# Moving the feed-forward weights' preparation one head later, and its sums into spare score columns

## The chip, the cores and the metric

The kernel runs on all 8 NeuronCores of one Trainium2 chip, as one program with different data on each core. The metric is the device time of the slowest core in microseconds (us), as the median of several executions. The profile is of one execution; its numbers below are those of core 0, the slowest (the page's own core).

## The reference, cut to what matters

A pre-norm transformer block on `x` of 4 x 1024 x 256, in fp32: attention with 16 heads of 128, then a gated feed-forward layer with quantised weights, both with a residual.

```python
x = x + attn(layernorm(x), W_K, W_Q, W_V, W_O)     # causal softmax, 16 heads
x = x + ffn(layernorm(x), w1, w2, w3)

def quantize(w):                                    # to -1, 0, 1
    gamma = mean(abs(w))
    return clip(round(w / (gamma + 1e-8)), -1, 1)
def ffn(x, w1, w2, w3):
    x1, x2 = x @ quantize(w1).T, x @ quantize(w2).T
    return (sigmoid(x1) * x2) @ quantize(w3).T
```

The three feed-forward weights hold 704 x 256 numbers each. Only the mean of their absolute values and the quantised numbers are needed, and neither depends on `x`: this work can be done at any time before the feed-forward layer begins.

## The kernel before, in words

Each core takes one of the 4 sequences and every second query row of it: 512 queries in 4 tiles of 128, against all keys up to the diagonal. Every fp32 product is split: each operand is kept as a rounded part ("hi") and a rest ("lo"), and a product is three matmuls (hi x hi, hi x lo, lo x hi), on TensorE (PE). For each result in PSUM, ScalarE (ACT) writes the hi part and VectorE (DVE) then the lo part; for the transposed probabilities the lo part is made on GpSimd (POOL).

**The order of work.** Each engine walks through a list of steps `(kind, head, i)` written out by hand: `PE_BEFORE`, then `PE_HEAD` for the turns t = 2 to 14, then `PE_AFTER`, and the same for ACT and DVE. A turn of PE does, for head t, the four score tiles (S); for head t-2 the product of probabilities and values (AV) and the output projection (O); for head t+1 the key and query projections (QK); and two quarters of a value projection (V). The V steps of turn 2 were done ahead of it, so that turn is shorter. ACT does in a turn the exponentials (S), the hi parts of the next weights (W), the hi part of z of head t-2 (AE), of V and QK, and in between the hi parts of the turned probabilities of head t-1 (PH, line 640). POOL's program (lines 559 to 577) has, in turn t: the four lo parts of head t-1 (`turned_lo`, line 547), the lo parts of two weights (`split`, line 511), then whatever is extra. SP issues the DMAs: in turn t 16 moves that transpose the probabilities of head t by blocks (line 426), the loads of weights, and the extra loads.

**The ring.** QK, V, O, and one step G write their results to three PSUM banks in turn (`PJ_RING = 3`). `PJ` is the list of all steps that use this ring. Step number n may start on PE only when DVE has drained step n-3 (`pj_free`, semaphore `pj_out`). The scores have four further banks: `scores[0]` and `scores[1]`, of 1024 columns each; tiles 0 and 2 of a head use 256 and 768 columns of `scores[0]`, tiles 1 and 3 use 512 and 1024 of `scores[1]`. A score tile waits until the exponential of the tile two before it is done (line 873). AV uses one bank of its own, `z_bank`; AV of tile place i waits for POOL's i-th lo part (line 932).

**The feed-forward weights' preparation** is spread over the turns:

- SP loads w3 into `raw_ff` at the start (line 460), and the other two in turns 1 and 2, each after a wait for the absolute sum of the one before (lines 477 to 480). These waits stand after the turn's other DMAs, so whatever SP has to issue next stands behind them.
- ACT takes the absolute sums in turns 2, 3 and 4, right after the hi part of z (AE 0, 1, 2): step ABS, line 673, one activation of 128 x 1536 with an accumulator each.
- POOL clears padding in turn 2 (lines 572 to 575).
- In turn 4, after QK 5 2, PE multiplies the three sums by a matrix of ones (step G, line 956), to add them over the partitions. It waits for a bank of the ring and for the third sum. DVE reads the product and writes the limits (lines 771, 772), waits for both writes and frees the bank.
- POOL quantises in nine pieces, in turns 4 to 12 (`QUANT_SLOT`), three instructions of 128 x 512 each (lines 524, 526, 528). SP reloads `raw_ff` twice, in turns 6 and 9.

The feed-forward layer itself (UP, DN) comes after turn 15 and waits for all nine pieces. Its down products use the ring's banks by `len(PJ)` (line 402), so they follow the ring whatever its length.

Of the kernel before, what the change touches and what calls it, by code (L numbers as in the profile page):

```python
# [36 lines left out]
LB = 2  # L37
# [139 lines left out]
    return W_FIRST[i] if (t, i) < (0, 4) else w_step(t, i - 4)  # L177


LIMITS = [(("G", 0, 0), ("QK", 5, 2))]  # L180
ABS_OF = (2, 0, 1)
QUANT_OF = (1, 0, 2)
ABS_AFTER = [(("ABS", 0, 0), ("AE", 0, 0)), (("ABS", 1, 0), ("AE", 1, 0)), (("ABS", 2, 0), ("AE", 2, 0))]
QUANT_SLOT = {4 + n: (n // 3, n % 3) for n in range(9)}
PE_STEPS = all_steps(PE_BEFORE, PE_HEAD, PE_AFTER, LIMITS)
ACT_STEPS = all_steps(ACT_BEFORE, ACT_HEAD, ACT_AFTER, ABS_AFTER)
DVE_STEPS = all_steps(DVE_BEFORE, DVE_HEAD, DVE_AFTER, LIMITS)

PJ = [s for s in PE_STEPS if s[0] in ("V", "QK", "O", "G", "T")]
PJ_AT = {s: n for n, s in enumerate(PJ)}  # L190
AV_AT = {s: n for n, s in enumerate(s for s in PE_STEPS if s[0] == "AV")}
HI_AT = {s: n for n, s in enumerate(s for s in ACT_STEPS if s[0] in ("V", "QK", "T"))}
Z_AT = {s: n for n, s in enumerate(s for s in ACT_STEPS if s[0] == "AE")}
assert PJ == [s for s in DVE_STEPS if s[0] in ("V", "QK", "O", "G", "T")]
assert list(HI_AT) == [s for s in PJ if s[0] in ("V", "QK", "T")]
assert list(Z_AT) == [s for s in DVE_STEPS if s[0] == "AE"]

# [3 lines left out]
def build(nc, xk, xq, mask, wqkv, wo, w1, w2, w3, out):  # L201
# [5 lines left out]
    with ExitStack() as ctx:  # L207
# [103 lines left out]
        def pj_ready(eng, s, kind, h, i):  # L311
            eng.wait_ge(s, PJ_AT[kind, h, i] + 1)
# [31 lines left out]
        def keys_of(j):  # L344
            return (j + 1) * DIAG

        def ln_bank(n):
            return (z_bank[:, :], scores[1][:, 0:CW], scores[0][:, 0:CW], scores[0][:, CW:2 * CW], scores[1][:, 0:CW], scores[0][:, CW:2 * CW])[n]

# [79 lines left out]
        @block.sync  # L429
        def _(sp):  # L430
            def load_x(n):
                sp.dma_start(arena[:, n * LB * D:(n + 1) * LB * D], xk[n]).then_inc(x_in[n], 16)

            def load_w(part, g):
                src = wo[g] if part == "o" else wqkv[g][:, {"qk_0": slice(0, QKW), "qk_1": slice(QKW, 2 * QKW),
                                                            "v": slice(2 * QKW, 2 * QKW + VW)}[part]]
                sp.dma_start(w_raw(part), src).then_inc(w_in[part], 16)

            def load_ff(i):
                if i < 2:  # L440
                    sp.dma_start(raw_ff[:, :].rearrange("p (t f) -> p t f", t=DT)[:, :, 0:F],
                                 (w1, w2)[i].rearrange("(t p) f -> p t f", p=P)).then_inc(ff_in, 16)
                else:
                    down = raw_ff[:, :].rearrange("p (t d) -> p t d", t=FT)
                    sp.dma_start(down[:, 0:FT - 1, :], w3[0:(FT - 1) * P, :].rearrange("(t p) d -> p t d", p=P)).then_inc(ff_in, 16)
                    sp.dma_start(down[rows(FT - 1), FT - 1, :], w3[(FT - 1) * P:F, :]).then_inc(ff_in, 16)

            load_x(0)
            load_x(1)
            load_w("v", 0)  # L450
            load_x(2)
            load_w("qk_0", 0)
            load_x(3)
            sp.dma_start(hidden_keys[:, S - DIAG:], mask).then_inc(mask_in, 16)
            load_w("qk_1", 0)

            sp.wait_ge(w_in["qk_0"], 16)
            load_w("o", 0)
            sp.dma_start(flat(stream), xq).then_inc(xq_in, 16)
            load_ff(ABS_OF[0])  # L460
            for part, g in W_FIRST[:-1]:
                sp.wait_ge(w_split, W_AT[part, g] + 1)
                load_w(part, g + 1)
            for t in range(LAST):
                sp.wait_ge(tr_done, s_at(t, QT))
                wait(sp, pl_done, QT * (t - 1))
                if t == 0:
                    sp.wait_ge(ln_turned, XN)
                for a in range(POOL_FROM[t] if t < POOL_HEADS else NB):
                    for c in range(NB):  # L470
                        move(sp, t, a, c)
                for part, g in W_FIRST[-1:] * (t == 0) + [w_step(t, i) for i in range(2)]:
                    if g + 1 < NG:

                        sp.wait_ge(w_split, W_AT[part, g] + 1)
                        load_w(part, g + 1)
                if t in (1, 2):

                    sp.wait_ge(ff_abs, t)
                    load_ff(ABS_OF[t])  # L480
                if t in QUANT_SLOT and QUANT_SLOT[t] in ((0, 2), (1, 2)):

                    n = QUANT_SLOT[t][0] + 1
                    sp.wait_ge(ff_quant, 3 * n)
                    load_ff(QUANT_OF[n])
            for r in range(QT - 1):
                store(sp, r)
            sp.wait_ge(out_done, 16 * QT)
# [3 lines left out]
        def _(pool):  # L492
# [66 lines left out]
            for t in range(H):  # L559
                for n in range(QT * (t > 0)):  # L560
                    turned_lo(t - 1, n)
                if t < POOL_HEADS:
                    pool.wait_ge(tr_done, s_at(t, QT))
                    pool.wait_ge(ln_turned, XN)
                    for a in range(POOL_FROM[t], NB):
                        for c in range(NB):
                            move(pool, t, a, c)
                if t < LAST:
                    for i in range(2):
                        if w_step(t, i) in W_AT:  # L570
                            split(w_step(t, i))
                if t == 2:
                    hold(ff_abs, 1)
                    for i in range(DT):
                        gp.memset(raw_ff[:, i * FP + F:(i + 1) * FP], 0.0).then_inc(ff_pad, 1)
                if t in QUANT_SLOT:
                    quantise(*QUANT_SLOT[t])
# [101 lines left out]
        def _(dve):  # L679
# [12 lines left out]
            for kind, h, i in DVE_STEPS:  # L692
# [59 lines left out]
                elif kind == "O":  # L752
                    if (h, i) == (0, 0):
                        dve.wait_ge(xq_in, 16)
                    if h >= BY_HALF:

                        earlier = [s for s in PJ[:PJ_AT[kind, h, i]] if s[0] == kind and s[2] == i]
                        pj_ready(dve, pj_out, *earlier[-1])
                    dve.wait_ge(s_rec, h + (i if h == LAST else 0) + 1)
                    pj_ready(dve, pj_done, kind, h, i)  # L760
                    for b in range(OB):
                        r = OB * i + b
                        last = ve.scalar_tensor_tensor(out=stream[:, r, :], in0=pj_bank(kind, h, i)[:, b * D:(b + 1) * D],  # L763
                                                       scalar=row_rec[:, h, r:r + 1], in1=stream[:, r, :],
                                                       op0=ALU.mult, op1=ALU.add)
                    last.then_inc(pj_out, 1)
                elif kind == "G":

                    pj_ready(dve, pj_done, kind, h, i)
                    sums = pj_bank(kind, h, i)[:, 0:3]  # L770
                    ve.tensor_scalar(limit[:, :], sums, 0.5 / (F * D), 0.5 * EPS_Q, ALU.mult, ALU.add).then_inc(ff_limit, 1)
                    ve.tensor_scalar(neg_limit[:, :], sums, -0.5 / (F * D), -0.5 * EPS_Q, ALU.mult, ALU.add).then_inc(ff_limit, 1)  # L772
                    dve.wait_ge(ff_limit, 2)
                    dve.sem_inc(pj_out, 1)
                elif kind == "UP":
                    n = ff_at(h, i)
                    dve.wait_ge(sig_done, n + 1)

                    wait(dve, hid_hi, n - FF_RING + 1)
                    wait(dve, hid_lo, n - FF_RING + 1)  # L780
                    ve.tensor_tensor(product_of(n, i), up_bank(n)[rows(i), product_columns(i)], gate(n, i), ALU.mult).then_inc(hid_done, 1)
                elif kind == "HI":
                    n = ff_at(h, i)
                    dve.wait_ge(hid_hi, n + 1)
                    lo_part(hidden("lo", h, i), product_of(n, i), hidden("hi", h, i), hid_lo)
                elif kind == "OUT":
                    for r in range(LB):
                        dve.wait_ge(down_done, 1 if h == 0 else 2 + r)
                        dst = stream[:, LB * h + r, :]
                        ve.tensor_tensor(dst, down_place(h, r), dst, ALU.add).then_inc(down_added, 1)  # L790
# [3 lines left out]
        def _(pe):  # L794
# [26 lines left out]
            for kind, h, i in PE_STEPS:  # L821
# [129 lines left out]
                                         lambda n: w_o[(h // HG) % 2, n][:, h % HG, :])])  # L951
                    last.then_inc(pj_done, 1)
                elif kind == "G":
                    pj_free(pe, kind, h, i)
                    pe.wait_ge(ff_abs, 3)
                    te.matmul(pj_bank(kind, h, i)[:, 0:3], ones[:, :], abs_sum[:, :], start=True, stop=True).then_inc(pj_done, 1)
                elif kind == "UP":
                    n = ff_at(h, i)
                    if i == 0:
# [69 lines left out]
```

## Time and profile before

| | us |
|---|---|
| device time, median of 3 executions | 290.22 (290.2 to 290.54) |
| profiled execution: first to last instruction, slowest core | 288.4 |
| the same, over the eight cores | 287.7 to 288.4 |
| PE busy | 281.6 (98%) |
| DVE / ACT / POOL busy | 217.4 / 186.2 / 186.5 |

The page gives no time of the profiled execution other than this span of its instructions; some 1.8 us lie between it and the median (290.22 - 288.4), before the first and after the last instruction. The granted clock of PE is full in all 40 slices of the span and 0.999 to 1.000 on every core. In the timeline and the chain the first number is the start in us from the span's first instruction, the second the duration in us; square brackets hold the idle time of that engine just before, and what ended it.

### The profile page before, as it was taken

The page shows a single profiled execution, that of the slowest core. Times are in us where ns is not written, and L with a number is a line of the kernel's source. Part 1 is how long each engine was busy: PE and PEld are TensorE (multiplying, and loading weights), DVE is VectorE, ACT ScalarE, POOL GpSimd, SP SyncE. Part 2 cuts the span into 40 slices and gives each one's busy share as a digit, 9 for nine tenths or more (in the row PEclk, how much of TensorE's full clock was granted, in tenths as well). Part 3 has the DMA queues.
Part 4 walks back from the last instruction along what each step waited for, and adds up shares of the span by engine and source line. Part 5 has one row for each costly group of instructions (what it writes and reads, how often), then busy time and mean ns, then how long its engine had stood idle before and what let it go on. Part 6 is the DMA issues. An engine that isn't in the chain of part 4 may idle for free.

```text
span 288.4 us, 5268 instructions; the slowest of 8 cores (287.7 to 288.4 us)
## 1 busy us (share of the span) xinstructions
PE 281.6 (98%) x1770; PEld 254.8 (88%) x1770; DVE 217.4 (75%) x447; ACT 186.2 (65%) x363; POOL 186.5 (65%) x155
## 2 busy tenths in 40 slices
PE   7999999999999999999999999999999999999996
PEld 7878888888988898998989898989898998999995
DVE  5778698787876878686878687777878687577875
ACT  1457587968595666766766767666666666674452
POOL 3603958583829698796969696979889635581200
PEclk9999999999999999999999999999999999999999
DMA  5951746777754354546545354765253523300002
GB/s 161 236 160 38 185 108 160 172 192 183 189 138 119 98 120 121 129 120 186 136 129 136 94 128 107 191 156 131 70 132 74 125 57 94 92 0 3 0 2 73
DMA packets 19690, 34.23 MB, mean 119 GB/s; under 512 B 4624, under 2 KB 6672, under 8 KB 19664
## 3 DMA queue, kind: packets, MB, share of 16 engines
q1 hardware_dynamic: 19136, 32.79, 45.0%
q0 software_dynamic: 384, 0.98, 1.4%
q8 instruction: 14, 0.23, 0.3%
q10 hardware_dynamic: 144, 0.13, 0.1%
q14 instruction: 12, 0.10, 0.1%
HBM read 13.70 MB, written 0.52 MB: 49 GB/s over the span
## 4 chain that ended last, share of the span: by engine, by line
PE 88%; DVE 5%; ACT 3%; POOL 1%; issue 1%; DVEq 0%; POOLq 0%; ACTq 0%
PE pj L801 40%; PE scores L801 18%; PE z_bank L936 16%; PE scores L968 4%; PE pj L978 2%; PE z_bank L818 2%; PE pj L812 2%; PE scores L904 1%; PE z_bank L921 1%; DVE scores L734 1%; DVE probs L743 1%; PE pj L889 1%; ACT probsT_hi L640 1%; ACT k_hi L607 1%; POOL probsT_lo L547 1%
## 5 line engine op out<-in xcount | busy, mean ns | idle before, releaser
L547 POOL TENSOR_TENSOR probsT_lo<-arena,probsT_hi 128x1024 fp32r<-128x1024 f32 (+3 forms) x60 | 92.5, 1571 | 54.1 <-ACT probsT_hi L640 54.1
L629 ACT ACTIVATE probs<-scores,neg_max 128x256 f32<-128x256 f32 (+3 forms) x60 | 47.8, 796 | 29.1 <-DVE neg_max L734 29.0
L734 DVE CUSTOM_DVE_ANT_0 scores<-scores,hidden_keys 128x256 f32<-128x256 f32 (+1 forms) x64 | 52.6, 825 | 14.6 <-PE scores L801 14.5
L743 DVE STREAM_TRANSPOSE probs<-probs 128x256 f32<-128x256 f32 (+3 forms) x60 | 50.5, 842 | 12.6 <-ACT probs L629 12.4
L640 ACT ACTIVATE probsT_hi<-arena 128x1024 fp32r<-128x1024 f32 (+3 forms) x60 | 42.4, 735 | 0.0
L615 ACT ACTIVATE v_hi<-pj 128x512 fp32r<-128x512 f32 x32 | 19.1, 598 | 31.1 <-PE pj L801 28.6
L936 PE MATMUL z_bank<-probsT_hi,v_hi 128*128 128x64 f32 (+3 forms) x112 | 35.1, 314 | 0.5 <-POOL probsT_lo L547 0.5
L801 PE MATMUL pj<-xT_hi,w_qk_hi 128*128 128x512 f32 x90 | 35.5, 394 | 0.1
L801 PE MATMUL pj<-xT_lo,w_qk_hi 128*128 128x512 f32 x90 | 35.3, 393 | 0.0
L936 PE MATMUL z_bank<-probsT_lo,v_hi 128*128 128x64 f32 (+3 forms) x112 | 35.2, 315 | 0.0
L936 PE MATMUL z_bank<-probsT_hi,v_lo 128*128 128x64 f32 (+3 forms) x112 | 35.2, 314 | 0.0
L801 PE MATMUL pj<-xT_hi,w_qk_lo 128*128 128x512 f32 x90 | 35.0, 389 | 0.0
L801 PE MATMUL scores<-k_hi,q_hi 128*128 128x512 f32 (+1 forms) x96 | 34.6, 360 | 0.3 <-ACT probs L629 0.2
L801 PE MATMUL scores<-k_lo,q_hi 128*128 128x512 f32 (+1 forms) x96 | 34.3, 357 | 0.0
L801 PE MATMUL scores<-k_hi,q_lo 128*128 128x512 f32 (+1 forms) x96 | 34.0, 354 | 0.0
L684 DVE TENSOR_TENSOR k_lo<-pj,k_hi 128x512 fp32r<-128x512 f32 x32 | 22.0, 689 | 14.4 <-ACT k_hi L607 14.4
L801 PE MATMUL pj<-w_v_hi,xT_hi 128*128 128x256 f32 x112 | 31.9, 284 | 0.6 <-DVE k_lo L684 0.3
L801 PE MATMUL pj<-w_v_hi,xT_lo 128*128 128x256 f32 x112 | 31.6, 282 | 0.0
L801 PE MATMUL pj<-w_v_lo,xT_hi 128*128 128x256 f32 x112 | 31.6, 282 | 0.0
L763 DVE SCALAR_TENSOR_TENSOR stream<-pj,row_rec,stream 128x256 f32<-128x256 f32 x64 | 27.8, 476 | 0.2 <-DVE neg_limit L772 0.2
L607 ACT ACTIVATE k_hi<-pj 128x512 fp32r<-128x512 f32 x32 | 19.1, 598 | 13.1 <-PE pj L801 12.3
L511 POOL TENSOR_TENSOR w_qk_lo<-raw_qkv,w_qk_hi 128x512 fp32r<-128x512 f32 x16 | 20.8, 1302 | 8.7 <-ACT w_qk_hi L599 8.7
(124 smaller groups left out, 706.9 us busy)
## 6 DMA issues: line engine op xcount, KB each, us to landing
arena<-probs SPq DMA_DIRECT2D x228, 80.0 KB, 2.1
raw_qkv<-wqkv SPq DMA_DIRECT2D x24, 256.0 KB, 3.7
raw_ff<-w SPq DMA_DIRECT2D x3, 704.0 KB, 6.1
raw_o<-wo SPq DMA_DIRECT2D x8, 256.0 KB, 3.2
raw_ff<-w SPq DMA_DIRECT2D x2, 640.0 KB, 6.5
arena<-xk SPq DMA_DIRECT2D x4, 256.0 KB, 4.5
arena<-probs POOLq DMA_DIRECT2D x12, 80.0 KB, 2.9
stream<-xq SPq DMA_DIRECT2D x1, 512.0 KB, 7.9
```

The lines of the kernel that those rows point to most:

```text
L511: gp.tensor_tensor(w_place(*key, "lo"), w_raw(key[0]), w_place(*key, "hi").bitcast(f32), ALU.subtract).then_inc(w_split, 1)
L547: gp.tensor_tensor(turned_probs("lo", r), cells_of(turned[h % 2], r), turned_probs("hi", r).bitcast(f32), ALU.subtract).then_inc(pl_done, 1)
L607: sc.activation(qk_part("hi", i), pj_bank(kind, h, i)[:, :], ACT.Copy, scale=-SCALE if i == 1 else 1.0).then_inc(pj_hi, 1)
L615: sc.activation(dst, pj_bank(kind, h, i)[:, :], ACT.Copy).then_inc(pj_hi, 1)
L629: sc.activation(cells_of(probs[h % 2][:, :], i), by_cell(src), ACT.Exp, bias=neg_max[:, h, i:i + 1], scale=-1.0, accum_out=row).then_inc(s ...
L640: sc.activation(turned_probs("hi", r), cells_of(turned[h % 2], r), ACT.Copy).then_inc(ph_done, 1)
L684: ve.tensor_tensor(dst, src, hi.bitcast(f32), ALU.subtract).then_inc(done, 1)
L734: ve.tensor_tensor_reduce(out=tile, in0=tile, in1=hidden_keys[:, S - keys_of(i):], scale=1.0, scalar=LARGEST, op0=ALU.add, op1=ALU.min, ac ...
L743: ve.transpose(own, own).then_inc(tr_done, 1)
L763: last = ve.scalar_tensor_tensor(out=stream[:, r, :], in0=pj_bank(kind, h, i)[:, b * D:(b + 1) * D], scalar=row_rec[:, h, r:r + 1], in1=st ...
L801: last = te.matmul(dst, a, b, start=n == 0, stop=n == len(todo) - 1)
L936: last = te.matmul(z_bank[:, kb * OWN:Q], v[(h // HG) % 2, m][:, kb, head], probsT[p][:, kb, kb * OWN:Q], start=kb == KB - 1 and (m, p) == ...
```

## The change

`FF_FROM = 1` moves the preparation one head later. The absolute sums follow AE 1, 2 and 3 instead of AE 0, 1 and 2 (turns 3, 4, 5); G stands after QK 6 2 (turn 5); SP's loads of the second and third weight come in turns 2 and 3, the padding in turn 3, and the nine pieces of quantisation in turns 5 to 13. SP's two reloads move with their pieces, to turns 7 and 10. G is no longer a step of the ring: it writes columns 768 to 770 of `scores[0]`, which no score tile of the kernel uses, and waits for no bank; DVE waits for G by a semaphore of its own, `ff_sum`, and no longer waits for its own two writes to free a bank.

```diff
-LIMITS = [(("G", 0, 0), ("QK", 5, 2))]
+LIMITS = [(("G", 0, 0), ("QK", 6, 2))]
-ABS_AFTER = [(("ABS", 0, 0), ("AE", 0, 0)), (("ABS", 1, 0), ("AE", 1, 0)), (("ABS", 2, 0), ("AE", 2, 0))]
-QUANT_SLOT = {4 + n: (n // 3, n % 3) for n in range(9)}
+FF_FROM = 1
+ABS_AFTER = [(("ABS", n, 0), ("AE", FF_FROM + n, 0)) for n in range(3)]
+QUANT_SLOT = {4 + FF_FROM + n: (n // 3, n % 3) for n in range(9)}
-PJ = [s for s in PE_STEPS if s[0] in ("V", "QK", "O", "G", "T")]
+PJ = [s for s in PE_STEPS if s[0] in ("V", "QK", "O", "T")]
+        def sums_place():
+            return scores[0][:, keys_of(LB):keys_of(LB) + 3]
 # SP
-                if t in (1, 2):
-                    sp.wait_ge(ff_abs, t)
-                    load_ff(ABS_OF[t])
+                if t in (FF_FROM + 1, FF_FROM + 2):
+                    sp.wait_ge(ff_abs, t - FF_FROM)
+                    load_ff(ABS_OF[t - FF_FROM])
 # POOL
-                if t == 2:
+                if t == FF_FROM + 2:
 # DVE, step G
-                    pj_ready(dve, pj_done, kind, h, i)
-                    sums = pj_bank(kind, h, i)[:, 0:3]
+                    dve.wait_ge(ff_sum, 1)
+                    sums = sums_place()
 ...
-                    dve.wait_ge(ff_limit, 2)
-                    dve.sem_inc(pj_out, 1)
 # PE, step G
-                    pj_free(pe, kind, h, i)
                     pe.wait_ge(ff_abs, 3)
-                    te.matmul(pj_bank(kind, h, i)[:, 0:3], ones[:, :], abs_sum[:, :], start=True, stop=True).then_inc(pj_done, 1)
+                    te.matmul(sums_place(), ones[:, :], abs_sum[:, :], start=True, stop=True).then_inc(ff_sum, 1)
```

## Rows read from the trace of the kernel before

**Rows 1.** The page: its head.
```profile
span 288.4 us, 5268 instructions; the slowest of 8 cores (287.7 to 288.4 us)
```
**Rows 2.** The waits of PE: us in total, times, longest.
```profile
PE z_bank L936 <- POOL probsT_lo L547: 0.5, 1, 0.5
PE pj L801 <- DVE k_lo L684: 0.3, 1, 0.3
```
**Rows 3.** Stretches of turns 3, 4, 5: length, then busy time of each engine (instructions).
```profile
56.74:72.99 16.25, 15.76 (x99) 14.17 (x97) 12.85 (x25) 11.35 (x22) 10.54 (x10) 1.00 0.78 208
72.99:89.56 16.57, 16.19 (x101) 14.45 (x100) 12.42 (x26) 11.80 (x22) 9.70 (x8) 1.00 0.60 146
89.56:105.09 15.53, 15.53 (x98) 14.08 (x97) 11.76 (x23) 10.44 (x20) 12.10 (x9) 1.00 0.45 113
```
**Rows 4.** Timeline of PE, turns 2 and 3.
```profile
51.96 0.39 PE L801 MATMUL pj<-xT_hi,w_qk_lo 128*128 128x512 f32 x1
...
54.14 0.28 PE L801 MATMUL pj<-w_o_hi,z_lo 128*128 128x256 f32 x1
54.48 0.50 PE L801 MATMUL pj<-xT_hi,w_qk_hi 128*128 128x512 f32 x1
...
58.30 0.28 PE L936 MATMUL z_bank<-probsT_lo,v_hi 128*128 128x128 f32 x1
59.06 0.35 PE L936 MATMUL z_bank<-probsT_hi,v_hi 128*128 128x192 f32 x1 [0.49 <-POOL probsT_lo L547]
...
67.15 0.39 PE L801 MATMUL pj<-xT_hi,w_qk_lo 128*128 128x512 f32 x1
```
**Rows 5.** Timeline of ACT, turns 2, 3 and 5.
```profile
51.64 1.49 ACT L673 ACTIVATE w_down<-raw_ff 128x1536 fp32r<-128x1536 f32 x1
...
53.10 0.60 ACT L607 ACTIVATE k_hi<-pj 128x512 fp32r<-128x512 f32 x1
53.58 1.06 ACT L640 ACTIVATE probsT_hi<-arena 128x1024 fp32r<-128x1024 f32 x1
...
67.64 0.60 ACT L607 ACTIVATE k_hi<-pj 128x512 fp32r<-128x512 f32 x1 [0.17 <-PE pj L801]
...
100.24 1.05 ACT L640 ACTIVATE probsT_hi<-arena 128x1024 fp32r<-128x1024 f32 x1
```
**Rows 6.** The chain that ended last: start us, us, what; turn 3.
```profile
57.19 1.83 POOL probsT_lo L547
```
**Rows 7.** Line 426 in 40 to 52 us: the moves of head 1.
```profile
L426 SPq DMA_DIRECT2D arena<-probs x12: 512/591/800, 42.4 to 49.5; - x12
...
DMA to landing us min/median/max: 2.0/2.5/3.1
```
**Rows 8.** Timeline of PE and its weight loads (PEld) around G, turn 4.
```profile
86.15 0.39 PE L801 MATMUL pj<-xT_hi,w_qk_lo 128*128 128x512 f32 x1
86.15 0.41 PEld L956 LDWEIGHTS pj<-abs_sum,ones 128*128 128x128 f32 x2
...
86.77 0.39 PE L801 MATMUL pj<-w_o_hi,z_hi 128*128 128x256 f32 x1
...
87.47 0.28 PE L801 MATMUL pj<-w_o_hi,z_lo 128*128 128x256 f32 x1
88.02 0.39 PE L801 MATMUL pj<-w_v_hi,xT_hi 128*128 128x256 f32 x1 [0.27 <-DVE k_lo L684]
```
**Rows 9.** Timeline of DVE, turn 4.
```profile
85.85 0.87 DVE L763 SCALAR_TENSOR_TENSOR stream<-pj,row_rec,stream 128x256 f32<-128x256 f32 x2
87.27 0.69 DVE L684 TENSOR_TENSOR k_lo<-pj,k_hi 128x512 fp32r<-128x512 f32 x1 [0.55 <-ACT k_hi L607]
```
**Rows 10.** Timeline of POOL, its own turns 4 and 14.
```profile
94.12 1.59 POOL L524 TENSOR_SCALAR w_up<-raw_ff,neg_limit 128x512 fp32r<-128x512 f32 x1
...
241.32 6.16 POOL L547 TENSOR_TENSOR probsT_lo<-arena,probsT_hi 128x1024 fp32r<-128x1024 f32 x4 [8.13 <-ACT probsT_hi L640]
```
**Rows 11.** Timeline of SP, turn 4.
```profile
81.87 10.17 SPq L426 DMA_DIRECT2D arena<-probs  x16
```

More of the change, by code:

```diff
@@ L193 @@
 Z_AT = {s: n for n, s in enumerate(s for s in ACT_STEPS if s[0] == "AE")}
-assert PJ == [s for s in DVE_STEPS if s[0] in ("V", "QK", "O", "G", "T")]
+assert PJ == [s for s in DVE_STEPS if s[0] in ("V", "QK", "O", "T")]
 assert list(HI_AT) == [s for s in PJ if s[0] in ("V", "QK", "T")]
```

## The prediction

> **What bounds the kernel now.** I read the head of the page first [rows 1]: 288.4 us in this execution, and the eight cores lie within 0.7 us of each other, so what is found on core 0 should hold for all. The stretches by turn come next [rows 3]. In turn 5 PE is busy for 15.53 of 15.53 us: an ordinary turn is bound by PE alone, and DVE, ACT and POOL have 3.4 to 5.1 us to spare in it. Turns 3 and 4 hold nearly the same matmuls (x99 and x101 against x98; in turn 4 two of them are G's) and take 16.25 and 16.57 us. So 0.72 us too many lie in turn 3 (16.25 - 15.53) and 1.04 us in turn 4 (16.57 - 15.53). The waits of PE then say for what [rows 2]: once for POOL's lo part of the probabilities, 0.5 us, and once for a k_lo of DVE, 0.3 us. The timeline puts the first at 59.06, in turn 3 [rows 4], and the second at 88.02, just behind G in turn 4 [rows 8]. Both are places that the change touches: the first stands downstream of the absolute sum that ACT takes in turn 2, the second in the ring that G uses. The rest of the kernel isn't touched by any wait of PE, so a gain can be no more than these stalls and a loss must be a new one.
>
> **Term a: the absolute sum leaves turn 2.** In turn 2 ACT runs ABS at 51.64 for 1.49 us, then k_hi at 53.10, then the first PH at 53.58 [rows 5]. POOL's lo part follows PH, and the second of its four pieces lasts from 57.19 to 59.02 [rows 6]; PE starts the matmul that reads it at 59.06 [rows 4]. Without ABS, k_hi waits for PE: its product's last matmul starts at 51.96 and lasts 0.39 [rows 4], to 52.35. How long ACT takes to follow is seen in turn 3, where k_hi had to wait: last matmul 67.15 + 0.39 = 67.54, k_hi at 67.64 [rows 4, 5], so 0.10. k_hi would start at 52.45, which is 0.65 earlier than 53.10, and not 1.49 earlier: the rest of ABS lay over PE's own product. PH would follow at 53.58 - 0.65 = 52.93 if its data is there. Of the 12 moves on SP's queue the last starts at 49.5, takes up to 0.80 to issue, and the longest landing of them is 3.1 from issue: 52.6 at the latest [rows 7], 0.3 before it is wanted. POOL does nothing but wait for PH here, so its second piece ends at 59.02 - 0.65 = 58.37.
> When is PE there? It passes 58.30 with the last matmul before the stall; such matmuls follow each other at 0.12 (between 86.77 and 87.47 lie five gaps, 0.70 in all, one of them stretched by 0.10 [rows 8]), so it was ready at 58.42, and it also waited in turn 2, at 54.48, for a bank that k_lo frees: after 54.14 it could have gone on at 54.26, so 0.22 [rows 4]. That wait goes too (k_lo follows k_hi), so PE is ready at 58.20, and the data comes at 58.37 + 0.04 = 58.41. PE still waits some 0.2, and the start of this matmul moves from 59.06 to 58.41: **0.65 us**. The bounds: nothing, if the moves' landing holds PH after all; 0.72 + 0.22 = 0.94, if POOL is in time and the whole excess goes.
>
> **What the absolute sums cost where they go.** Turns 3 and 4 hold an ABS before and after. In turn 3, k_hi behind it still waited for PE (0.17 idle before 67.64 [rows 5]), so the sum is covered there. Turn 5 gets one new, at the same place of the same lists, with PE setting the pace: in turn 4, with ABS, all the excess is explained by the ring (below). The cost is 0, taken from turn 4's row. The cover is ACT's wait for the next product; if it were gone, k_hi would come late by up to 0.65 as in turn 2, and that is the upper end.
>
> **Term b: G leaves the ring.** The order on PE is QK 2, G, O 1, V. With G in the ring each step behind it waits for one that is one place nearer. O 1 waits for the drain of O 0, which DVE ends at 85.85 + 0.87 = 86.72 [rows 9]; PE starts O 1 at 86.77 [rows 8]. V waits for k_lo, ready at 87.27 + 0.69 = 87.96 [rows 9]; PE starts it at 88.02, though O 1 had sent its last matmul at 87.47 and V could have followed at 87.59: 0.43. Both matmuls behind a wait also last 0.39 instead of 0.28 [rows 8], about 0.10 each. Without G the ring asks O 1 for the drain of QK 1 and V for that of O 0 (86.72), both long done. What stays is G itself. Its two weight loads end at 86.15 + 0.41 = 86.56; with O's first matmul right behind, at about 86.60 instead of 86.38 (0.23 after 86.15), G costs 0.22. So of the excess of 1.04 the part that goes is 0.17 (86.77 to 86.60) + 0.43 + 0.20 = **0.80 us**, and 0.22 + 0.80 = 1.02 accounts for the turn's 1.04. The bounds: 0.43 if only the wait for k_lo goes, 1.04 if G's own time is hidden too.
> TensorE: Matmul & The Clock Gate of the Trainium skill (section Back-to-back issue gap) gives about 60 cycles, 25 ns at 2.4 GHz, to a matmul of at most 64 columns: by that G's two matmuls would cost 0.05 us, and this term would be 0.97 by estimate. The trace bears it out for the matmul but not for its load: 0.41 for the two [rows 8].
>
> **What costs nothing.** POOL: in its turn 4 it loses three instructions of at most 1.59 us [rows 10], some 4.7 us, and gets them in turn 13, ahead of the lo parts at 241.32. Before these it is idle for 8.13 us [rows 10], so 3.4 are left. The turns between keep one piece each. SP: the load behind the second sum now stands ahead of the moves of turn 4, which began at 81.87 and took 10.17 us [rows 11]. A wait for ABS delays them by at most the 1.49 of the sum and one issue, say 2 us; the last then lands by 81.87 + 2 + 10.17 + 3.1 = 97.1, and ACT wants it at 100.24 [rows 5]. In turn 2 the opposite happens and the moves come earlier. The two reloads go one turn later together with the pieces that they wait for. DVE's two writes of the limits stay; its wait for them goes, some 0.2 us on an engine with 3.8 to spare [rows 3]. The new place of the sums is written between two uses of that half of `scores[0]` by tiles 2, with no wait.
>
> **The sum.** 0.65 + 0.80 = 1.45 us: the profiled span goes from 288.4 to about 286.95, and with the same 1.8 around it the median from 290.22 to **288.8**, 0.5% faster.
>
> **The rivals.**
> *Only the ring's stall goes* (0.80, 289.4), because PH in turn 2 is held by something else than ACT's order. For it: the landings leave just 0.3 us [rows 7]. Against: PH began at once behind k_hi at 53.58 [rows 5].
> *All goes* (0.94 + 1.04, 288.2): PE finds POOL's piece in time and G hidden. For it: POOL is late by only 0.2 in my working. Against: G's loads are on PE's own queue.
> *Slower: POOL's turn 13.* The one piece that is new near the end delays the lo parts of head 13, and so AV and all that follows; no turn comes after in which PE could make it up. Its 4.7 us lie in 8.13, so it decides only from 3.4 us above that, and to undo 1.45 and be 0.6 over, the three instructions must take 4.7 + 3.4 + 2.1 = 10.2 us, more than twice their rows. Then 290.9. Against: such pieces ran in turns 4 to 12 while PE was busy without a gap [rows 3].
> *It moves only the stall*: ABS in turn 5 or an earlier PE meets another late buffer and gives back what was won, 290.2. For it: 0.65 is what ABS cost in turn 2. Against: turns 3 and 4 carried one without it.
>
> **How the numbers follow.** Chances: forecast (288.4 to 289.1 around 288.8) 0.68; only the ring 0.13; all 0.08; moved stall 0.07; slower 0.04. What a measurement of this kernel can tell from no change is about 0.2%, 0.6 us. The range reaches over the forecast, most of the rival above and the one below: 288.2 to 289.7. Faster by more than that bound: the first three cases with a little off, 0.87. Same 0.09, slower 0.04.
>
> **What would show it.** After: no wait of PE for k_lo behind G, which then stands in turn 5; turn 4 at 15.5 us and turn 5 at about 15.75; turn 3 at about 15.8, with a wait of about 0.2 for POOL left; no gap at 54.48; ABS first at about 65 us, with k_hi behind it still waiting for PE; POOL's nine pieces from its turn 5 on and still 3 us idle before head 13's lo parts. It is wrong if turn 3 keeps its 0.72, if turn 5 shows more than G, or if a turn from 10 on is longer than 15.53.

## The result and the profile after

The change makes the kernel some 0.4% faster: the median goes from 290.22 us to 289.02 us (288.87 to 289.23 in five executions), 1.20 us less, and the ratio over all executions is 0.9955 with a 95% interval of 0.9945 to 0.9966. The forecast was 288.8 in a range of 288.2 to 289.7. In the profiled execution the slowest core takes 287.3 us instead of 288.4 [rows 1].

The head of the page and its first two rows, of the kernel after:

```profile
span 287.3 us, 5266 instructions; the slowest of 8 cores (286.2 to 287.3 us)
## 1 busy us (share of the span) xinstructions
PE 280.4 (98%) x1770; PEld 254.1 (88%) x1770; DVE 217.2 (76%) x447; ACT 186.3 (65%) x363; POOL 186.5 (65%) x155
```

The instructions of each kind are as many as before and take the same time on DVE, ACT and POOL. What changed is when they run. The stretches by turn show it (core 3 of the kernel after; start and end, length, busy time of PE, its weight loads, DVE, ACT and POOL with instructions, granted clock, DMA share, GB/s); the first four are turns 2 to 5, the last is turn 13:

```profile
43.25:56.41 13.16, 12.91 (x73) 11.27 (x72) 10.30 (x20) 10.65 (x21) 9.23 (x10) 1.00 0.68 169
56.41:72.51 16.10, 15.87 (x98) 14.23 (x97) 12.79 (x25) 11.37 (x22) 10.09 (x8) 1.00 0.64 170
72.51:88.05 15.54, 15.54 (x98) 14.09 (x97) 11.98 (x24) 11.80 (x22) 8.84 (x9) 1.00 0.65 166
88.05:103.81 15.76, 15.76 (x100) 14.31 (x99) 12.20 (x26) 11.80 (x22) 8.88 (x7) 1.00 0.50 130
...
228.13:243.67 15.54, 15.54 (x98) 14.09 (x97) 11.98 (x24) 9.92 (x19) 11.82 (x9) 1.00 0.35 85
```

Turn 2 of the kernel before ran from 43.21 to 56.74 on its core 0; the stretch with those bounds has this row:

```profile
43.21:56.74 13.53, 13.25 (x74) 11.27 (x74) 10.41 (x20) 11.90 (x23) 8.98 (x10) 1.00 0.67 150
```

Against that row and [rows 3], turn 2 is 0.37 us shorter (13.53 to 13.16), turn 3 0.15 (16.25 to 16.10), turn 4 1.03 (16.57 to 15.54), and turn 5 is 0.23 longer (15.53 to 15.76), since G now stands in it. Sum: 0.37 + 0.15 + 1.03 - 0.23 = 1.32; the mean of the eight cores is 61.89 us for the four turns before and 60.54 after, 1.35 less. All turns behind take 15.54 on every core as before, turn 13 with its new piece of quantisation too: there POOL is busy for 11.82 of 15.54 us and PE without a gap.

PE around the two old stalls, timeline of the kernel after (start, us, engine, line, operation; idle time before it in brackets):

```profile
57.97 0.28 PE L939 MATMUL z_bank<-probsT_lo,v_hi 128*128 128x128 f32 x1
58.48 0.35 PE L939 MATMUL z_bank<-probsT_hi,v_hi 128*128 128x192 f32 x1 [0.23 <-POOL probsT_lo L552]
...
59.29 0.47 PE L804 MATMUL scores<-k_hi,q_hi 128*128 128x512 f32 x1
59.59 0.39 PE L804 MATMUL scores<-k_lo,q_hi 128*128 128x512 f32 x1
...
101.21 0.39 PE L804 MATMUL pj<-xT_hi,w_qk_lo 128*128 128x512 f32 x1
101.44 0.28 PE L958 MATMUL scores<-abs_sum,ones 128*128 128x3 f32 x2
101.58 0.36 PE L804 MATMUL pj<-w_o_hi,z_hi 128*128 128x256 f32 x1
101.78 0.28 PE L804 MATMUL pj<-w_o_lo,z_hi 128*128 128x256 f32 x1
...
102.25 0.28 PE L804 MATMUL pj<-w_o_hi,z_lo 128*128 128x256 f32 x1
102.37 0.28 PE L804 MATMUL pj<-w_v_hi,xT_hi 128*128 128x256 f32 x1
```

The wait for POOL, counted by the profile from the end of the matmul before it, fell from 0.49 to 0.23 us [rows 4]. Counted from where PE could have gone on, 0.12 after the start of that matmul, it fell from 0.64 (58.42 to 59.06) to 0.39 (58.09 to 58.48). O's first matmul starts 0.14 behind G's first (101.44 to 101.58) and its second 0.20 behind that, where 0.12 is the ordinary distance. V follows O at the ordinary 0.12 us (102.25 to 102.37) where 0.55 lay between them before [rows 8]. ACT in turns 2 and 3 of the kernel after:

```profile
52.50 0.60 ACT L612 ACTIVATE k_hi<-pj 128x512 fp32r<-128x512 f32 x1 [0.70 <-PE pj L804]
52.99 1.05 ACT L645 ACTIVATE probsT_hi<-arena 128x1024 fp32r<-128x1024 f32 x1
...
64.92 1.49 ACT L678 ACTIVATE w_down<-raw_ff 128x1536 fp32r<-128x1536 f32 x1
...
67.16 0.60 ACT L612 ACTIVATE k_hi<-pj 128x512 fp32r<-128x512 f32 x1 [0.18 <-PE pj L804]
```

k_hi now waits for PE (0.70 idle), at 52.50, where it came at 53.10 behind the sum [rows 5]; turn 2 begins 0.04 later on this core (43.25 for 43.21), so it is 0.64 earlier within the turn. The sum itself stands at 64.92, and k_hi behind it still waits for PE.

### The profile page after: what moved, and what is told of

Same layout as the page of the kernel before. It is cut to its first block, busy times and chain, and to the rows that moved or that the text cites. A ratio compares the mean times of both kernels' runs of the same rounds, so it can differ in the third digit from the quotient of the medians.

```text
span 287.3 us, 5266 instructions; the slowest of 8 cores (286.2 to 287.3 us)
## 1 busy us (share of the span) xinstructions
PE 280.4 (98%) x1770; PEld 254.1 (88%) x1770; DVE 217.2 (76%) x447; ACT 186.3 (65%) x363; POOL 186.5 (65%) x155
## 4 chain that ended last, share of the span: by engine, by line
PE 88%; DVE 3%; ACT 2%; DMA 2%; POOL 2%; issue 1%; SPq 0%; DVEq 0%; POOLq 0%; ACTq 0%
PE pj L804 41%; PE scores L804 18%; PE z_bank L939 17%; PE scores L970 4%; DMA raw_qkv<-wqkv 2%; PE pj L980 2%; PE pj L815 2%; PE scores L907 1%; PE z_bank L924 1%; ACT probsT_hi L645 1%; DVE probs L748 1%; PE pj L892 1%; DVE scores L739 1%; POOL probsT_lo L552 1%; PE scores L834 1%
## 5 line engine op out<-in xcount | busy, mean ns | idle before, releaser
L645 ACT ACTIVATE probsT_hi<-arena 128x1024 fp32r<-128x1024 f32 (+3 forms) x60 | 42.4, 734 | 0.0
L689 DVE TENSOR_TENSOR v_lo<-pj,v_hi 128x512 fp32r<-128x512 f32 (+1 forms) x38 | 25.3, 667 | 2.1 <-ACT v_hi L620 1.9
```

The costliest lines, as they stand in the source:

```text
L645: sc.activation(turned_probs("hi", r), cells_of(turned[h % 2], r), ACT.Copy).then_inc(ph_done, 1)
L689: ve.tensor_tensor(dst, src, hi.bitcast(f32), ALU.subtract).then_inc(done, 1)
```

## The experiments

All times below stand beside the kernel before on the same chip. Each turn's length comes from the stretch between the first score matmul of one turn and that of the next.

**G out of the ring, and nothing later.**

```diff
-LIMITS = [(("G", 0, 0), ("QK", 6, 2))]
-FF_FROM = 1
+LIMITS = [(("G", 0, 0), ("QK", 5, 2))]
+FF_FROM = 0
```

> Only the second half of the change: G leaves the ring for the spare score columns, while the absolute sums, G and the quantisation stay in the turns of before. Theory (two separate stalls that add up): turn 4 falls from 16.57 to 15.76 us, turns 2 and 3 stay at 13.52 and 16.27, and the time is 290.22 - 0.80 = 289.4. Rival (the gain comes from the later sums alone, and G's stall only moved into turn 3's old slack): turn 4 falls, but the time stays within 0.2 of 290.2.

Measured: 289.35 us, ratio 0.9967 (0.9955 to 0.9979). Turns 2, 3 and 4 of its core 5, in the same columns as above:

```profile
43.22:56.72 13.50, 13.21 (x73) 11.26 (x73) 10.41 (x20) 11.89 (x23) 8.98 (x10) 1.00 0.70 160
56.72:72.97 16.25, 15.76 (x99) 14.17 (x97) 12.84 (x25) 11.36 (x22) 10.54 (x10) 1.00 0.83 201
72.97:88.73 15.76, 15.76 (x101) 14.31 (x99) 12.20 (x26) 11.80 (x22) 8.88 (x7) 1.00 0.60 150
```

Turn 4 loses 0.81 (16.57 to 15.76), the two turns before it stay as they were, and the turn's gain is in the time: 290.27 - 289.35 = 0.92, with an interval of 0.6 to 1.3 from the ratio. Laid beside turn 4 of the kernel before, matmul by matmul, the 0.81 are 0.25 ahead of O's first matmul, 0.02 ahead of its second, 0.43 ahead of V's first and 0.10 ahead of V's second.

**One head later, with G in the ring.**

```diff
-PJ = [s for s in PE_STEPS if s[0] in ("V", "QK", "O", "T")]
+PJ = [s for s in PE_STEPS if s[0] in ("V", "QK", "O", "G", "T")]
 # and step G on PE and DVE as in the kernel before
```

> Only the first half of the change: sums, G and quantisation one head later, with G still in the ring and DVE still waiting to free its bank. Theory: turns 2 and 3 take 13.14 and 16.09 us as in the changed kernel, turn 4 is 15.54, and turn 5 takes 16.57, since G's stall of 1.02 goes with G; the sum is 0.54 to 0.55 below before, 289.7. Rival (the ring has slack in turn 5 because no absolute sum is left behind it): turn 5 is below 16.3.

Measured: 289.65 us, ratio 0.9980 (0.9971 to 0.9989). Turns 2 to 5 of its core 0:

```profile
43.24:56.38 13.14, 12.92 (x73) 11.28 (x72) 10.29 (x20) 10.65 (x21) 9.22 (x10) 1.00 0.69 168
56.38:72.48 16.10, 15.88 (x99) 14.24 (x97) 12.79 (x25) 11.36 (x22) 10.10 (x8) 1.00 0.60 155
72.48:88.02 15.54, 15.54 (x99) 14.09 (x97) 11.97 (x24) 11.80 (x22) 8.85 (x9) 1.00 0.67 165
88.02:104.56 16.54, 16.16 (x100) 14.42 (x99) 12.42 (x26) 11.80 (x22) 9.66 (x8) 1.00 0.57 146
```

Turns 2 and 3 are those of the changed kernel, and G's stall went with G into turn 5, which takes 16.54. The two halves of the change don't touch each other: by the turns the one is worth 0.81 us, the other 0.52, and their sum is the whole's 1.32. The times (0.92 and 0.62 below 290.27) agree with this within their intervals.

**One sum put back into turn 2.**

```diff
+    + [(("DUM", 0, 0), ("AE", 0, 0))]          # in ABS_AFTER
+                elif kind == "DUM":
+                    sc.activation(flat(ff_all[2]), raw_ff[:, :], ACT.Abs, accum_out=spare_sum[:, 0:1])
```

> The changed kernel with one more activation of 128x1536 with accumulator on ACT after AE 0 in turn 2, where the first absolute sum stood before; nothing waits for its result and SP's queue is as in the changed kernel. Theory (what turns 2 and 3 gained is ACT's k_hi coming earlier): turns 2 and 3 are back at 13.52 and 16.27, the time is 0.5 to 0.55 above the changed kernel, about 289.55. Rival (it is SP, whose moves of turn 2 no longer stand behind the load that waits for the sum): turns 2 and 3 stay at 13.14 and 16.09, 289.0.

Measured: 289.54 us, ratio 0.9974 (0.9964 to 0.9984). Turns 2 and 3 of its core 1:

```profile
43.27:56.79 13.52, 13.22 (x73) 11.26 (x73) 10.43 (x20) 11.91 (x23) 8.99 (x10) 1.00 0.69 167
56.79:73.06 16.27, 15.77 (x99) 14.18 (x98) 12.86 (x25) 11.37 (x22) 10.37 (x8) 1.00 0.57 146
```

With SP's queue as in the changed kernel and only ACT's 1.5 us back, both turns have their old lengths. So the gain of turns 2 and 3 is ACT's; the moves that SP issues earlier bring nothing by themselves. Those are the moves of head 2, which start at 52.61 in the changed kernel (core 3) and at 53.71 before (core 0). The moves of head 1, which PH reads in turn 2, start at 42.4 in both.

**The sums in the gaps of ACT.**

```diff
-ABS_AFTER = [(("ABS", n, 0), ("AE", FF_FROM + n, 0)) for n in range(3)]
+ABS_AFTER = [(("ABS", 0, 0), ("PH", 1, 3)), (("ABS", 1, 0), ("QK", 4, 2)), (("ABS", 2, 0), ("QK", 5, 2))]
-                if t == FF_FROM + 2:
+                if t == FF_FROM + 1:
```

> The changed kernel with the three absolute sums moved into the gaps that ACT's timeline shows: after PH 1,3 at the end of turn 2, after QK 4,2 in turn 3 and after QK 5,2 in turn 4; the padding is cleared in turn 2. Theory (a sum is free where ACT waits for PE anyway): turns 2 to 5 as in the changed kernel within 0.05, SP's moves of turns 3 and 4 start 1 us earlier, the time is 289.0. Rival (the remaining 0.55 of turn 3 hangs on ACT's load behind AE 1): turn 3 falls below 16.0. Second rival (the gap of turn 2 is too short, and the exponential of head 3 comes late): turn 3 rises by 0.1 or more.

Measured: 289.89 us, ratio 0.9988 (0.9979 to 0.9997): slower than the changed kernel. I missed this. Turns 2 and 3 are as expected (13.14 and 16.08), but turn 4 takes from 15.54 to 17.00 us, by core. The first row is turn 4 of core 7, the slowest, and the second the sum in ACT's timeline of that core:

```profile
72.16:89.16 17.00, 16.06 (x98) 14.21 (x97) 12.12 (x24) 13.11 (x24) 8.69 (x7) 1.00 0.60 161
```
```profile
72.63 1.49 ACT L678 ACTIVATE w_up<-raw_ff 128x1536 fp32r<-128x1536 f32 x1 [1.77 <-DMA raw_ff<-w]
```

The second sum waits 1.77 us for its weight's load, which takes 8.6 us from its issue to land on this core, 7.3 on core 0, and 5.7 at the median of such loads in the changed kernel. Twenty moves of the probabilities are issued in the same stretch (60 to 76 us); whether they are what slows it was not tried. And v_hi and the exponential of turn 4 stand behind the waiting sum. On core 0, where ACT takes this sum at 71.2 without waiting, turn 4 is 15.54. The place in the gap was right for ACT and wrong for the data. The first sum has no such wait: it found its gap of turn 2 on all cores, where turns 2 and 3 keep the lengths of the changed kernel. So moving this sum alone neither costs nor brings anything there.

**V ahead of the stall.** Turn 3 keeps 0.55 us over an ordinary turn. PE waits for POOL there, so twelve matmuls of V that wait for nothing of the kind go ahead, first with the first sum in turn 2's gap:

```diff
+PE_STEPS.remove(("V", 2, 0))
+PE_STEPS.insert(PE_STEPS.index(("AV", 1, 1)), ("V", 2, 0))
-ABS_AFTER = [(("ABS", n, 0), ("AE", FF_FROM + n, 0)) for n in range(3)]
+ABS_AFTER = [(("ABS", 0, 0), ("PH", 1, 3))] + [(("ABS", n, 0), ("AE", FF_FROM + n, 0)) for n in (1, 2)]
```

> The changed kernel with PE's V 2,0 placed ahead of AV 1,1 in turn 3 (twelve matmuls, 1.42 us, that need nothing from POOL), and the first absolute sum taken after PH 1,3 at the end of turn 2, where ACT has a gap of 1.72 us that the run with the sums in gaps showed to be long enough; the other two sums stay behind AE 2 and AE 3, so none waits for its load. Theory (turn 3's last 0.55 is POOL's lo part 0.2 to 0.4 late, and the exponential behind it): V fills the wait, turn 3 falls from 16.09 to 15.6 to 15.7, the time is 288.6. Rival (the work that V pushes back, the score tiles 2 and 3 and their exponentials, is late in turn): turn 3 stays above 15.95.

and then with the sum left in turn 3 (the first two lines of the diff alone):

> The same move of V 2,0 alone, with the first absolute sum where the changed kernel has it, behind AE 1 in turn 3. Theory (a sum behind AE is free only while ACT's following work waits for PE): V pushes the exponential of tile 3 and AE 1 back by 1.0 us, the sum of 1.57 us then makes v_hi and k_hi late, and PE waits for the ring in front of O 1,0 and QK 4,2 by 0.5 to 0.9 us: turn 3 is 16.2 to 16.6 and the time 289.2 to 289.5. Rival (the sum is free here as in turns 4 and 5): turn 3 as without it, 15.6 to 15.7.

These two, and the two that follow, ran on another chip, on which the kernel before took 292.86 us at that time, with a lower granted clock of PE for a stretch on several cores (the last section). Times: 289.82 us, ratio 0.9907 (0.9876 to 0.9938), and 292.3 us, ratio 0.9967 (0.9944 to 0.9990). Where the clock is full, turn 3 is the same on this chip as on the first (16.09 us on core 0 of the run with G twice, below). Here is turn 3 of core 2 of the first of the two runs, then of the second:

```profile
55.50:71.34 15.84, 15.78 (x98) 14.00 (x97) 12.64 (x25) 11.35 (x22) 10.38 (x8) 1.00 0.66 157
```
```profile
55.65:72.22 16.57, 15.80 (x98) 14.02 (x97) 12.73 (x25) 11.24 (x22) 9.97 (x8) 1.00 0.59 163
```

The waits of PE in turn 3, from the timelines of the first (its weight load) and the second:

```profile
67.00 0.19 PEld L806 LDWEIGHTS pj<-w_o_hi,z_hi 128*128 128x128 f32 x1 [0.48 <-DVE v_lo L691]
```
```profile
67.87 0.39 PE L806 MATMUL pj<-w_o_hi,z_hi 128*128 128x256 f32 x1 [0.77 <-DVE v_lo L691]
```

In both, the wait for POOL is gone and another has come for v_lo, in front of O 1,0. Without the sum turn 3 gains 0.25 us of the 0.4 to 0.5 expected (15.84 for 16.09; the expectation's 15.6 to 15.7 was missed), and with the sum it loses 0.48 (16.57, within the 16.2 to 16.6 expected). The sum that was free behind AE 1 in the changed kernel isn't once the exponentials in front of it are late.

**The whole preparation two heads later**, with V ahead as above:

```diff
-LIMITS = [(("G", 0, 0), ("QK", 6, 2))]
-FF_FROM = 1
+LIMITS = [(("G", 0, 0), ("QK", 7, 2))]
+FF_FROM = 2
```

> The whole preparation one more head later (sums in turns 4 to 6, G behind QK 7,2, nine pieces of quantisation in turns 6 to 14), with V 2,0 ahead of AV 1,1 as before. It tries POOL's last turns: in turn 14 POOL has 3.8 us of idle time ahead of head 14's lo parts, and a piece takes 4.65. Theory (the lo part is then 0.85 late, but its successor had 0.71 of idle time in front): turn 3 is 15.6 to 15.7, turn 6 takes 15.76 instead of turn 5, and the stretch behind the last regular turn grows from 43.5 by at most 0.15; 288.6. Rival (the tail is bound by POOL's lo parts): the tail grows by 0.6 to 0.85, 289.3.

Measured: 291.68 us, ratio 0.9940 (0.9910 to 0.9970). POOL at the end, timeline of its core 0:

```profile
249.63 1.30 POOL L535 TENSOR_TENSOR w_down<-raw_ff,w_down 128x512 fp32r<-128x512 f32 x1
250.88 3.79 POOL L554 TENSOR_TENSOR probsT_lo<-arena,probsT_hi 128x256 fp32r<-128x256 f32 x3
254.88 2.39 POOL L554 TENSOR_TENSOR probsT_lo<-arena,probsT_hi 128x1024 fp32r<-128x1024 f32 x1 [0.21 <-ACT probsT_hi L647]
```

Head 14's first lo part follows the ninth piece with no idle time, and by the last one POOL waits for ACT again, 0.21 us as before. The stretch behind the last regular turn takes 43.4 to 43.6 us on the eight cores, as in the kernel before. So even a piece in turn 14 costs the end nothing that shows. Turn 3 is 15.87, as with V ahead and no sum in turn 3, and missed the 15.6 to 15.7 in the same way.

**G twice.**

```diff
+                    te.matmul(sums_place(), ones[:, :], abs_sum[:, :], start=True, stop=True)
                     te.matmul(sums_place(), ones[:, :], abs_sum[:, :], start=True, stop=True).then_inc(ff_sum, 1)
```

> The changed kernel with G's product issued twice in a row. Theory (G costs PE its two weight loads of 0.19 to 0.23 us each, less what runs beside the matmul before it): turn 5 goes from 15.76 to 16.1 to 16.2. Rival (the price is a fixed one for leaving and entering the ring's products, so a second product is nearly free): turn 5 below 15.9.

Turn 5 of its core 0 (it ran once, and its time of 292.2 us is not used, since the granted clock was lower on cores 4 to 7 in turn 2 and on two of them in turn 4):

```profile
87.69:103.68 15.99, 15.99 (x102) 14.54 (x101) 12.32 (x26) 11.80 (x22) 9.11 (x7) 1.00 0.49 121
```

15.99, on all eight cores. A second product costs 0.23 us, like the first: 0.22 of 15.76 over 15.54. Neither expectation was met, but the price is one per product, not a fixed one. I had taken the lengths of a product's two weight loads, some 0.2 each, one after the other. In this trace loads overlap: ordinary ones last 0.19 and start 0.11 to 0.12 apart, and two at that pace are 0.22 to 0.24.

**Half of V ahead.** The whole V pushed the score tiles back by more than the stall was long. Six of its matmuls, 0.71 us, are enough to cover it. The first sum stands in ACT's gap of turn 2, as in the run with the whole V ahead:

```diff
-ABS_AFTER = [(("ABS", n, 0), ("AE", FF_FROM + n, 0)) for n in range(3)]
+ABS_AFTER = [(("ABS", 0, 0), ("PH", 1, 3))] + [(("ABS", n, 0), ("AE", FF_FROM + n, 0)) for n in (1, 2)]
+PE_STEPS.insert(PE_STEPS.index(("AV", 1, 1)), ("VH", 2, 0))     # V 2,0 stays in its place
-                    for b in range(2):
+                    for b in range(1 if (h, i) == (2, 0) else 0, 2):
+                elif kind == "VH":
+                    pj_free(pe, "V", h, i)
...
```

> As the run with V 2,0 before the stall (first absolute sum in ACT's gap at the end of turn 2), but only the first six of V's twelve matmuls, 0.71 us, go ahead of AV 1,1; the other six stay behind AV 1,3. Theory (the whole V pushed the score tiles back by 1.0 us, so that v_lo came 0.32 us late for O 1,0; half of it pushes them back by only some 0.3): POOL's lo part is in time and so is v_lo, turn 3 falls from 16.09 to 15.55 to 15.65, 0.5 us below the changed kernel, 288.5 where before is 290.22. Rival (v_lo is late whatever goes ahead, for it stands behind the transpose and z_lo on DVE): turn 3 is 15.8 or more.

Measured on the second chip, at a time when its clock was full on all cores: 288.27 us (288.14 to 288.53) beside 290.19, ratio 0.9932 (0.9919 to 0.9944). Turns 2 and 3 of its core 2, and PE at the old stall:

```profile
43.13:56.27 13.14, 12.90 (x73) 11.27 (x73) 10.32 (x20) 10.64 (x21) 9.24 (x10) 1.00 0.69 168
56.27:71.80 15.53, 15.53 (x98) 14.08 (x97) 12.75 (x25) 11.46 (x22) 10.11 (x8) 1.00 0.71 172
```
```profile
57.84 0.28 PE L945 MATMUL z_bank<-probsT_lo,v_hi 128*128 128x128 f32 x1
57.95 0.33 PE L805 MATMUL pj<-w_v_hi,xT_hi 128*128 128x256 f32 x1
...
58.59 0.28 PE L805 MATMUL pj<-w_v_hi,xT_lo 128*128 128x256 f32 x1
58.72 0.25 PE L945 MATMUL z_bank<-probsT_hi,v_hi 128*128 128x192 f32 x1
```

Turn 3 is now an ordinary turn, 15.53 on all cores; PE is busy in all of it. The version is faster than both kernels: by the ratios 0.9932 and 0.9955, whose intervals don't meet, it takes some 0.7 us more off, and by turn 3 0.56 (16.09 to 15.53). The sum's new place is no part of this, as the run with the sums in the gaps shows (turn 3 there is 16.08).

**And a weight's hi part later in turn 2**, on top of it:

```diff
+ACT_BEFORE.remove(("W", 1, 5))
+    + [(("W", 1, 5), ("S", 2, 1))]             # in ABS_AFTER
```

> As the run with half of V before, and ACT's hi part of the value weights (W 1,5) moves from ahead of the first exponential of turn 2 to behind the second. PE waits there at about 46.05 us for that exponential. Theory: the exponential starts 0.1 to 0.15 us earlier, since VectorE's maximum is ready just before, turn 2 falls from 13.14 to 13.0; 0.6 us below the changed kernel. Rival (the weight's hi part, now 0.5 us later, delays the exponentials of tiles 2 and 3 or POOL's split): turn 2 is 13.14 or more.

Measured: 288.49 us, ratio 0.9938 (0.9924 to 0.9952), turn 2 from 13.13 to 13.18 us by core: nothing gained. The exponential in question, in ACT's timeline of core 0:

```profile
45.20 0.47 ACT L636 ACTIVATE probs<-scores,neg_max 128x256 f32<-128x256 f32 x1 [0.41 <-DVE neg_max L741]
```

ACT is free 0.41 us earlier and waits for DVE's maximum. The weight had stood in time in which ACT would have waited anyway.

## Why the prediction was right, and where it was off

**What bounds the kernel:** right. PE alone sets the pace of the ordinary turns, and no turn outside 2 to 5 moved. One reading was too wide: the two waits of [rows 2] aren't the only ones. The same view has a wait of 0.2 us for an exponential, at 46.02 in turn 2, and others at the start, but the change touches none of these; the kernel after has the one of turn 2 too, at 46.05.

**Term a, 0.65 us forecast, 0.52 to 0.54 found.** POOL's side was as worked out. k_hi waits for PE, PH follows, and POOL's part is in time for a matmul at 58.48 on a core whose turn 2 begins 0.04 later, so 0.62 earlier than before against the forecast 0.65. That it is ACT's sum and nothing of SP's, the run with one sum back shows. Two steps were off.

The first is when PE gets there, and by it turn 3: "at about 15.8" was forecast and 16.08 to 16.10 found. Turn 2 lost 0.37 and not 0.22. Of this, 0.22 is the wait at 54.48, and 0.10 and 0.05 are a slow restart behind it: before, the next matmul followed after 0.33 where the kernel after has 0.24, and O's second followed its first after 0.17 instead of 0.12. Such a restart was counted in term b and not here. So PE is ready earlier than forecast and waits longer for POOL, 0.39 where the working has 0.21 (58.20 to 58.41). That the profile's 0.23 looks like the forecast 0.2 is chance, since the profile counts from another point. This step moves time from turn 3 to turn 2 and leaves the sum alone.

The second costs most of the 0.1 that is missing. I took what follows the stall as shifted with it. But score tile 2 of turn 3 waits for the exponential of tile 0, which comes earlier by less than PE does: in the rows above it starts at 59.29, and the next matmul follows after 0.30 instead of 0.23. That gives back some 0.07. In my working this stood nowhere, though the rule of line 873 was in front of me. With half of V ahead, the same two matmuls are 0.23 apart again (59.41 and 59.64 on its core 2).

**Term b, 0.80 forecast, 0.80 to 0.81 found.** Turn 4 lost 1.03 and turn 5 took 0.22 for G; the ring alone gives 16.57 to 15.76, and with G in the ring turn 5 is 16.54. Of the parts, the wait of V is right to the digit, 0.43, and the slow restart behind it 0.10. In front of O 0.17 and a restart of 0.10 were forecast; 0.25 and 0.02 were found, the same sum, because O's first matmul stays slow behind G, wait or no wait (0.36 long, the next after 0.20). G costs 0.22 as forecast, 0.14 ahead of O's first matmul and 0.08 ahead of its second. The figure of the Trainium skill cited there (TensorE: Matmul & The Clock Gate, section Back-to-back issue gap), 25 ns for each of G's two matmuls, does not set G's price: the trace gives 0.22 for the first product and 0.23 for the second. Nor does the trace bear that figure out for the matmul, as the prediction has it, since 0.14 and not 0.05 lie between G's start and O's. The two weight loads, 0.41 together before [rows 8], overlap with their neighbours and fit the price at the pace of the other loads, as the run with G twice shows.

**What was to cost nothing** did: the sum in turn 5, POOL's piece in turn 13, SP's load ahead of the moves of turn 4. Of POOL's idle time ahead of head 13's lo parts, 3.54 us were left where 3.4 were forecast:

```profile
240.04 6.14 POOL L552 TENSOR_TENSOR probsT_lo<-arena,probsT_hi 128x1024 fp32r<-128x1024 f32 x4 [3.54 <-ACT probsT_hi L645]
```

**The sum.** 1.45 forecast, 1.32 to 1.35 by the turns, 1.20 by the medians, 1.0 to 1.6 by the ratio's interval. The miss of term a explains 0.1 of it. The 0.1 to 0.2 that remain between turns and medians are less than what the cores differ in before turn 2, which begins between 42.4 and 43.3 us from core to core in both kernels; the slowest core of an execution sets its time. That it is this and nothing else was not shown. The median, 289.02, is 0.2 above the forecast 288.8.

**The rivals.** "Only the ring's stall goes" is refuted by the two halves, run apart. "All goes" failed on G, whose 0.22 stays, and on turn 3, which keeps 0.55 over an ordinary turn. The moved stall exists, but as 0.07 us. For the slower case the run two heads later shows that it was far off: a piece even one turn nearer to the end left the stretch behind the last regular turn as it was.

## What to carry to other kernels

When one engine sets the pace, compare the length of each repeated stage with the shortest: the excess names the stages worth reading, and its sum bounds what removing their waits can bring. A stage with other work, as turn 2 here, has no such base and must be read by itself: it held 0.37 of the gain. Work off the critical path was free here only in a gap in which the engine was idle and its data there, and only as long as the work in front kept its time: the same 1.5 us sum cost 0 in one place, 0.5 in another, and up to 1.5 where its load was late. A stall of 0.4 us in PE's fixed order was filled by 0.7 us of independent work; twice that, 1.4 us, put a new stall behind it. No other amount was tried.

## What the runs showed of the hardware that was not expected

On the second chip, some cores ran for a stretch at a lower granted clock although PE was busy in all of it. Core 5 in the run with V ahead shows turn 2, and then a stretch within it (the granted clock stands behind POOL's column, 0.82 and 0.81):

```profile
43.12:57.56 14.44, 14.44 (x74) 12.90 (x72) 10.29 (x20) 10.87 (x21) 9.49 (x11) 0.82 0.69 162
42.00:56.00 14.00, 14.00 (x68) 12.42 (x68) 10.55 (x22) 10.23 (x21) 9.05 (x10) 0.81 0.65 152
```

On the cores of the other die the turn took 13.13 to 13.17 us. The lower value is not a mixture: taken in pieces of half a microsecond, the clock is 0.81 in each from 41.5 to 56.5 and 1.00 ahead of it and behind it. So it is neither of the clock's two usual levels, 2.4 GHz (1.00) and 1.2 GHz (0.5); by estimate, 0.81 of 2.4, it is 1.95 GHz. PE was busy without a gap in the 3 us before the fall and in the 3 us after the return. In one turn this costs 1.3 us, as much as the whole change brings, which is why turns, not times, are compared for those runs.

It came to pairs of cores rather than to a die as a whole. In the run with V ahead it is cores 4 to 7 at 41 us; in the run with V ahead and the sum in turn 3, cores 4 and 5 at 41 us, but 6 and 7 at 87.5 us, in turn 5, which took 17.5 to 17.6 us on them and 15.76 on the others. In that run cores 0 and 1 had it too, for 5 us instead of 15, and so had cores 2 and 3, twice, in the run two heads later. Each time the clock was 0.81. In the two runs with half of V ahead, on the same chip, it was full on all cores, and the kernel before took 290.19 us beside them. What makes the clock fall was not tried.
